# Sixteen routed experts: every token in every expert, or tokens sorted into tiles of 128 slots

### What does this kernel compute?

```python
def ffn(x):                      # x: 512 tokens x 512, after a layer norm
    logits = x @ gate_w.T        # 512 x 16
    probs = softmax(logits)
    topv, topi = top_k(probs, 4)
    topv = topv / sum(topv, -1)
    W = zeros((T, E)).at[arange(T)[:, None], topi].set(topv)   # weight of a token in an expert
    h = silu(einsum('th,eih->tei', x, w1))                     # w1, w2: 16 x 512 x 512
    routed = einsum('tei,ehi,te->th', h, w2, W)
    gate, up = split(x @ shared_gu.T, 2)
    shared = silu(gate) * up @ shared_down.T
    return routed + shared
```

### Which lines change?

Tokens go only through the four experts that the router picks. The 2048 pairs of token and expert are sorted by expert into 31 tiles of 128 slots in DRAM, each tile with one expert. 31 is the most that 2048 pairs can need; all 31 are always computed. Both slot buffers are filled with zeros during attention. After the router, VectorE and five small matmuls work out each pair's slot, GpSimd scatters the tokens to their slots with 16 indirect transfers, and each tile is loaded, transposed, multiplied by the expert's first weight, passed through silu, transposed and multiplied by the second one, in plain fp32 and without a split. Weights stand in a ring of four experts; TensorE reads from a table into a register which expert a tile has. The results are stored in slots, GpSimd gathers each token's four rows in 16 more indirect transfers, and VectorE adds them with their weights. The router's products move ahead of the shared expert's. In the diff lines are left out: the old experts' code, which stands above, the set-up of constants and buffers, and renamed buffers.

```diff
+TILES = (T * TOPK + NEXP * (P - 1)) // P
+RINGW = 4
+FULL = T // P
+AHEADX = 3
...
+    slot_x = nc.dram_tensor("slot_x", (TILES * P, D), F32, kind="Internal").ap()
+    slot_y = nc.dram_tensor("slot_y", (TILES * P, D), F32, kind="Internal").ap()
...
+                def empty_slots(rows_of_slots, h):
+                    eng.wait_ge(const_c, 10)
+                    eng.wait_ge(st_ready, PAIRS * h + 1)
+                    for j in range(0, TILES, 8):
+                        n = min(8, TILES - j)
+                        eng.dma_start(rows_of_slots[j * P:(j + n) * P, :].rearrange("(j p) n -> p j n", p=P),
+                                      xd[:, 0, 0:1, :].to_broadcast([P, n, T])).then_inc(s_empty, 16)
...
+                    if has_next and not has_next2:
+                        empty_slots(slot_y, h)
                     if not has_next:
+                        eng.wait_ge(s_empty, 2 * 16 * len(range(0, TILES, 8)))
...
+                empty_slots(slot_x, 1)
...
+                eng.wait_ge(pool_added, POOL_ADDS)
+                eng.memset(xd[:, 0, 0, :], 0.0).then_inc(const_c, 1)
+                eng.wait_ge(const_c, 10)
...
+            HBANK, YBANK, HTBANK, XTBANK = (0, 5), (1, 2), (3, 4), (6, 7)
+            UBANK = (4, 5, 6, 0)
+            SHARED = 1
+            SMALL = 7
+            returned = (gate, y, XN, AH)
...
-                with eng.Fori(0, NEXP - 2) as e:
-                    split_load(eng, e * 2 + NS + 3, rows(w1T[e + 2, :, :]), (NS + 3) % 2)
-                    split_load(eng, e * 2 + NS + 4, rows(w2T[e + 1, :, :]), NS % 2)
-                split_load(eng, 2 * (NEXP - 2) + NS + 3, rows(w2T[NEXP - 1, :, :]), (NS + 3) % 2)
+                def load_expert(e):
+                    for n, w in enumerate((w1T, w2T)):
+                        eng.dma_start(ring[:, e % RINGW, n, :].rearrange("p (k n) -> p k n", n=D), rows(w[e, :, :]))\
+                           .then_inc(s_expert[e % RINGW], 16)
+                eng.wait_ge(pe_out, OUT_Q)
+                load_expert(0)
+                eng.wait_ge(pool_bl, NS)
+                load_expert(1)
+                eng.wait_ge(pe_out, OUT_G)
+                load_expert(2)
+                eng.wait_ge(pe_out, OUT_U)
+                load_expert(3)
+                eng.wait_ge(dve_table, 2)
+                for e in range(RINGW, NEXP):
+                    done = eng.value_load(table[0:1, TILES + e - RINGW:TILES + e - RINGW + 1], min_val=1, max_val=TILES)
+                    eng.wait_ge(pe_y, done)
+                    load_expert(e)
+                for j in range(TILES):
+                    eng.wait_ge(s_y[j % 2], 16 * (j // 2 + 1))
+                    eng.sem_inc(tile_stored, 1)
                 for t in range(TT):
-                    eng.wait_ge(dve_acc, TT * (NEXP - 1) + t + 1)
+                    eng.wait_ge(dve_acc, TT * (TOPK - 1) + t + 1)
                     eng.dma_start(out[t * P:(t + 1) * P, :], X[:, t, :]).then_inc(s_out, 16)
...
+                eng.wait_ge(dve_slots, 1)
+                for n in range(TT * TOPK):
+                    eng.indirect_dma_start(out=slot_x[:, :],
+                                           out_offset=bass.IndirectOffsetOnAxis(ap=slot_i[:, n:n + 1], axis=0),
+                                           in_=XN[:, n // TOPK, :], in_offset=None,
+                                           bounds_check=TILES * P - 1, oob_is_err=False).then_inc(s_sent, 16)
+                for e in range(NEXP):
+                    eng.wait_ge(s_expert[e % RINGW], 32 * (e // RINGW + 1))
+                    eng.sem_inc(expert_here, 1)
+                for n in range(TOPK):
+                    last = NEXP - TOPK + n
+                    done = eng.value_load(table[0:1, TILES + last:TILES + last + 1], min_val=1, max_val=TILES)
+                    eng.wait_ge(tile_stored, done)
+                    eng.sem_inc(return_open, 1)
+                    for t in range(TT):
+                        eng.indirect_dma_start(out=returned[n][:, t, :].bitcast(F32), out_offset=None, in_=slot_y[:, :],
+                                               in_offset=bass.IndirectOffsetOnAxis(
+                                                   ap=slot_i[:, t * TOPK + n:t * TOPK + n + 1], axis=0),
+                                               bounds_check=TILES * P - 1, oob_is_err=False).then_inc(s_back[n], 16)
...
+                    eng.activation(hh[:, m, :], y[:, m, :], ACT.Copy).then_inc(act_hs, 1)
+                def load_tokens(j):
+                    wait(eng, pe_xt, j - AHEADX + 1)
+                    eng.dma_start(xg[:, j % AHEADX, :], slot_x[j * P:(j + 1) * P, :]).then_inc(s_xg[j % AHEADX], 16)
+                def take_tokens(j):
+                    eng.wait_ge(pe_xt, j + 1)
+                    wait(eng, pe_h, j - AHEADX + 1)
+                    eng.activation(xt[:, j % AHEADX, :, :].rearrange("p k n -> p (k n)"), psum[:, XTBANK[j % 2], :],
+                                   ACT.Copy).then_inc(act_xt, 1)
+                def silu(j):
+                    eng.wait_ge(pe_h, j + 1)
+                    wait(eng, pe_ht, j - 1)
+                    eng.activation(hs[:, j % 2, :], psum[:, HBANK[j % 2], :], ACT.Silu).then_inc(act_h, 1)
+                def take_hidden(j):
+                    eng.wait_ge(pe_ht, j + 1)
+                    wait(eng, pe_y, j - 1)
+                    eng.activation(ht[:, j % 2, :, :].rearrange("p k n -> p (k n)"), psum[:, HTBANK[j % 2], :],
+                                   ACT.Copy).then_inc(act_ht, 1)
+                def take_output(j):
+                    eng.wait_ge(pe_y, j + 1)
+                    wait(eng, s_y[j % 2], 16 * (j // 2))
+                    eng.activation(ysb[:, j % 2, :], psum[:, YBANK[j % 2], :], ACT.Copy).then_inc(act_y, 1)
+                def store_output(j):
+                    eng.wait_ge(act_y, j + 1)
+                    eng.dma_start(slot_y[j * P:(j + 1) * P, :], ysb[:, j % 2, :]).then_inc(s_y[j % 2], 16)
+                eng.wait_ge(s_sent, 16 * TT * TOPK)
+                for j in range(AHEADX):
+                    load_tokens(j)
+                for j in range(2):
+                    take_tokens(j)
+                    load_tokens(AHEADX + j)
+                silu(0)
+                take_tokens(2)
+                load_tokens(AHEADX + 2)
+                take_hidden(0)
+                for j in range(TILES):
+                    if j + 1 < TILES:
+                        silu(j + 1)
+                    take_output(j)
+                    if j + 1 < TILES:
+                        take_hidden(j + 1)
+                    store_output(j)
+                    if j + AHEADX < TILES:
+                        take_tokens(j + AHEADX)
+                    if j + 2 * AHEADX < TILES:
+                        load_tokens(j + 2 * AHEADX)
...
-                h_, l_ = weights(SG)
-                for m in range(KT):
-                    product3(eng, psum[:, m, :], h_, l_, AH, AL, slice(m * P, (m + 1) * P),
-                             ready=(act_hi, dve_lo, 2 * KT) if m == 0 else None).then_inc(pe_out, 1)
                 eng.wait_ge(act_gh, 1)
                 eng.wait_ge(dve_gl, 1)
                 for t in range(TT):
-                    ins = product3(eng, psum[:, 7, t * NEXP:(t + 1) * NEXP], AH, AL, gh, gl, slice(t * P, (t + 1) * P))
+                    ins = product3(eng, psum[:, SMALL, t * NEXP:(t + 1) * NEXP], AH, AL, gh, gl,
+                                   slice(t * P, (t + 1) * P), ready=(act_hi, dve_lo, 2 * KT) if t == 0 else None)
                 ins.then_inc(pe_out, 1)
+                h_, l_ = weights(SG)
+                for m in range(KT):
+                    product3(eng, psum[:, m, :], h_, l_, AH, AL, slice(m * P, (m + 1) * P)).then_inc(pe_out, 1)
+                counts = psum[:, SMALL, 0:(TT + 1) * NEXP].rearrange("p (t e) -> p t e", e=NEXP)
+                eng.wait_ge(tables_set, 9)
+                eng.wait_ge(dve_chosen, 1)
+                eng.matmul(psum[:, SMALL, 0:(TT + 1) * NEXP], below[:, :], chosen[:, :, :].rearrange("p t e -> p (t e)"),
+                           start=True, stop=False)
+                for t in range(TT):
+                    ins = eng.matmul(counts[:, t + 1:TT + 1, :], all1[:, :],
+                                     chosen[:, t:t + 1, :].to_broadcast([P, TT - t, NEXP]),
+                                     start=False, stop=(t == TT - 1))
+                ins.then_inc(pe_placed, 1)
                 h_, l_ = weights(SU)
                 for m in range(KT):
...
+                    if UBANK[m] < KT:
+                        eng.wait_ge(act_sg, UBANK[m] + 1)
+                    product3(eng, psum[:, UBANK[m], :], h_, l_, AH, AL, slice(m * P, (m + 1) * P)).then_inc(pe_out, 1)
                 h_, l_ = weights(SD)
                 eng.wait_ge(dve_gu, KT)
                 for t in range(TT):
-                    product3(eng, psum[:, 4 + t, :], hh[1], hl[1], h_, l_, slice(t * P, (t + 1) * P),
```

(228 more changed lines are left out.)

61 lines of the change are left out of this document (20 added, 41 removed).

### What does the profiler show before the change?

How to read it: one execution, slowest core, us unless ns; L and a number is a source line. 1 busy time by engine, 2 the same in 40 slices (tenths; PEclk the granted TensorE clock), 3 DMA queues, 4 the chain that set the end, 5 groups by cost and what they waited for, 6 DMA issues and landing times. The chain is left out here.

```text
span 1791.5 us, 26043 instructions
## 1 busy us (share of the span) xinstructions
PE 1752.7 (98%) x8771; PEld 1147.3 (64%) x8771; DVE 1038.2 (58%) x1514; ACT 776.7 (43%) x853; POOL 982.9 (55%) x386
## 2 busy tenths in 40 slices
PE   8999999999999999999999999999879999999999
PEld 6788888875555455554555554554357888888887
DVE  5434444458777777777777777777964352222222
ACT  4222222205555655556555555556613333333331
POOL 3110000106888988889888898888935144444441
PEclk9999999999999999999999999999999999999999
DMA  8475555563333333342333423322023042222220
GB/s 271 155 255 189 191 190 189 188 204 92 92 86 88 81 91 93 83 97 70 91 96 80 103 64 94 97 72 77 24 87 107 25 133 97 94 94 94 94 70 24
DMA packets 106579, 197.89 MB, mean 110 GB/s; under 512 B 9424, under 2 KB 42192, under 8 KB 98720
## 3 DMA queue, kind: packets, MB, share of 16 engines
q1 hardware_dynamic: 55184, 143.53, 27.9%
q10 hardware_dynamic: 50976, 52.43, 8.5%
q0 software_dynamic: 368, 1.25, 0.2%
HBM read 139.76 MB, written 57.41 MB: 110 GB/s over the span
## 5 line engine op out<-in xcount | busy, mean ns | idle before, releaser
L799 POOL TENSOR_TENSOR pool_sum<-pool_sum,prob 128x1024 f32<-128x1024 f32 x304 | 729.4, 2399 | 59.3 <-ACT prob L832 32.6
L989 DVE TENSOR_REDUCE mx<-psum 128x1 f32<-128x512 f32 x968 | 606.3, 684 | 187.2 <-PE psum L888 185.4
L832 ACT ACTIVATE prob<-psum 128x1024 f32<-128x1024 f32 x512 | 505.3, 1024 | 345.1 <-PE psum L917 332.3
L888 PE MATMUL psum<-ks,qmax 96*128 96x512 f32 x968 | 372.4, 430 | 0.3
L900 PE MATMUL psum<-prob,vh 128*32 128x512 f32 x2048 | 335.7, 599 | 0.3 <-ACT prob L832 0.3
L917 PE MATMUL psum<-qexp,ks 98*128 98x512 f32 x1024 | 325.2, 400 | 8.3 <-ACT prob L832 8.3
L900 PE MATMUL psum<-prob,ones 128*32 128x512 f32 x704 | 332.9, 599 | 0.0
L1176 POOL TENSOR_TENSOR bl<-raw,bh 128x2048 fp32r<-128x2048 f32 x38 | 175.3, 4619 | 264.7 <-ACT bh L1172 264.7
L888 PEld LDWEIGHTS psum<-ks,qmax 96*128 96x128 f32 x968 | 181.4, 187 | 204.6 <-issue 120.9
L917 PEld LDWEIGHTS psum<-qexp,ks 98*128 98x128 f32 x1024 | 185.4, 189 | 52.5 <-ACT prob L832 19.0
L900 PEld LDWEIGHTS psum<-prob,vh 128*32 128x32 f32 x2048 | 75.9, 109 | 176.4 <-issue 123.3
(11 more groups left out here) (161 smaller groups left out, 2099.2 us busy)
## 6 DMA issues: line engine op xcount, KB each, us to landing
ks<-kh_scratch SPq DMA_DIRECT2D x120, 256.0 KB, 4.0
kh_scratch<-khi ACTq DMA_DIRECT2D x16, 1024.0 KB, 4.3
kl_scratch<-klo ACTq DMA_DIRECT2D x16, 1024.0 KB, 6.3
v_scratch<-vsb ACTq DMA_DIRECT2D x16, 1024.0 KB, 5.1
vh<-v_scratch SPq DMA_DIRECT2D x16, 1024.0 KB, 4.9
raw<-w1T_dram SPq DMA_DIRECT2D x16, 1024.0 KB, 5.1
raw<-w2T_dram SPq DMA_DIRECT2D x16, 1024.0 KB, 5.1
craw<-ctxT_dram SPq DMA_DIRECT2D x15, 1024.0 KB, 5.5
```

Of the source, the lines that this page charges most:

```text
L799: eng.tensor_tensor(pool_sum[u][:, :, :], so_far, pair, ALU.add).then_inc(pool_added, 1)
L832: eng.activation(prob[:, at:at + 2, :], psum[:, 2 * b:2 * b + 2, :], ACT.Exp)\
L888: ins = eng.matmul(psum[:, bank, :], qmax[n][0:3 * E, qt * P:(qt + 1) * P], ks[n][0:3 * E, kc * CH:(kc + 1) * CH], start=True, stop=True)
L989: ins = eng.tensor_reduce(mx[:, qt, kc:kc + 1], psum[:, RING[at[2]], :], AX.X, ALU.max)
```

### How fast was the old version?

| | before |
|---|---|
| time, median of 3 runs | 1793.12 us (1790.86 to 1794.0) |
| the profiled execution | 1793.35 us, span 1791.5 us |
| TensorE matmul busy | 1752.7 us, 98% of the span |
| VectorE, ScalarE, GpSimd busy | 1038.2, 776.7, 982.9 us |
| DMA | 197.89 MB, mean 110 GB/s |
| granted TensorE clock, mean | 0.993 |

### What happened to the run time?

Change in run time: -5.3%.

| | before | after |
|---|---|---|
| time, median | 1791.99 us (4 runs, 1790.7 to 1794.0) | 1700.39 us (4 runs, 1697.88 to 1701.36) |
| ratio, 95% interval | | 0.9472 (0.9449 to 0.9494) |
| the profiled execution | 1793.35 us, span 1791.5 | 1700.81 us, span 1699.1 |
| TensorE matmul busy | 1752.7 us | 1649.5 us |
| DMA | 197.89 MB, 110 GB/s | 238.88 MB, 141 GB/s |

The kernel is 5.3% faster. The median of before is that of the three runs above and one more. The groups of the page after show what took the place of the split products: 31 tiles x 4 matmuls are 124 for each product, and again each plain fp32 matmul leaves two records, 248. The records follow each other every 0.43 us.

A forecast was written before the change was run, and what follows sets the result against it. The prediction took TensorE to bound the last stage: tiles start near 1442 us, 31 tiles take 264, final copy and stores 6, giving span 1712 and time about 1714 us, range 1690 to 1748.

The forecast's parts named there:

- The price of a matmul, read from attention: Attention's plain fp32 products: two records 0.42 us apart per matmul, so 0.85 us each; transposes there take 0.12 us.
- The price of a tile: Expert tiles on TensorE: eight fp32 matmuls 6.8 us, eight transposes 1.0, plus 0.7 estimated; 8.5 us, 264 for 31.
- the allowance: In each expert tile: 0.7 us added for register reads and waits, an estimate without a row.
- The start of the tiles: Between router and experts: router's products start at 1391.6, serial work follows, and tiles start near 1442 us.
- These three forecasts: Ahead of the tiles, estimated: sorting on VectorE 15 us, sixteen scatters about 25, loading the first tile with transposes some 5.
- some 10 us were to stick out: Ahead of the tiles: TensorE's shared expert, 144 matmuls in 34 us, covers the serial work except some 10 us.
- The end: After the last tile: the final copy and stores take about 6 us.
- Gathers hide behind empty tiles: In the tile loop: gathers follow the last filled tile and hide behind empty ones; no separate time added.
- TensorE stopping for each register read, the way to a slower kernel: In the tile loop: TensorE doesn't run ahead of register reads, 12 us a tile, 1822 us; slower had chance 0.07.

### Why was the prediction right, and which terms were off?

The forecast was 1714 us, faster; measured 1700.39.

**The main cause** is the number of blocks that TensorE multiplies: 16 experts x 4 groups of 128 tokens are 64 blocks, and after the change there are 31. At 24 fp32r matmuls of 0.23 us a block took TensorE 5.5 us, all of them some 353 us; a tile takes 7.75 us, all of them 240. Of these 113 us, 97 are left between the layer norm and TensorE's end, since the tiles need sorting, loading, filling and draining around them. The number format works against the gain. With plain fp32 alone, all tokens in all experts, the kernel took 1877.6 us; with sorted tiles on top of that it took 1700.39, so sorting, with all that it needs, is worth 177 us in that format. With three fp32r matmuls a product the kernel took 1793.02 us with all tokens and 1658.26 with sorted tiles (a stand-in that multiplies the same operands three times and makes no low parts), 135 us. Going from three products to plain fp32 costs 84.6 us on 64 blocks and 42.1 us on 31.

| time, us | three fp32r matmuls | plain fp32 |
|---|---|---|
| all tokens in all experts | 1793.02 | 1877.6 |
| 31 sorted tiles | 1658.26 | 1700.39 |

**The price of a matmul, read from attention: right, with one step left unsaid.** The prediction took a plain fp32 matmul of 512 columns at two records of 0.42 us, and transposes at 0.12 us. The tiles show 0.86 and 0.11 us. But the row of attention counts three records in each step of 0.43 us, as the code places three matmuls with 32 columns of weights side by side there. That one matmul with all 128 columns takes a step as long was assumed without a row; the changed kernel shows it.

**The price of a tile: too high by the one term that had no row.** The forecast was 8.5 us, of which 0.7 were an allowance for reading the expert's number into a register and for waits. The chain of work shows 7.74 to 7.75 us and no gap, so the allowance should have been zero: 264 us for 31 tiles became 240. This is the step that made the forecast too long.

**The start of the tiles: 1442 forecast, 1446.9 measured.** Sorting on VectorE took 17.2 us from the logits to the slots (1402.18 to 1419.35; forecast 15), 4.6 of them a wait for TensorE's counts. From the first scatter to the first tile's load it was 23.9 us (1420.24 to 1444.1; forecast 25), and from there to the first product 4.6 us (forecast 5). These three forecasts had no row behind them, so that each came out within some 2 us is partly luck. Nor do the terms that it names add up to the forecast: 1391.6 + 15 + 25 + 5 is 1436.6, and about 5 us are left to 1442. The router's own products, which the sum doesn't price, belong there. These 48 narrow matmuls took 10.1 us (1392.08 to 1402.18), because the granted clock was 0.50 in 8.3 of them; at the distance of 0.11 us that they had at the full clock, these 39 matmuls would have taken 4 us less. As forecast, most of the new serial chain is covered by the shared expert's products: some 10 us were to stick out, and 6.1 do, from the end of these products to the first transposes (1440.79 to 1446.92; 3.8 us of filler, matmuls whose results nobody uses, and 2.3 of waiting). With one scatter in place of sixteen the kernel gained 4.4 us within the last stage.

**Filling and draining the row of tiles** was not in the sum: 244.9 us for work of 240, 5.0 more. The first tile's first product took 5.0 us, not 3.44, at a granted clock of 0.70 after a wait, the first tiles wait for their copies, and so does the last one (1.25 us).

**The end: 6 us forecast, 7.3 measured,** as the last store and then the output's stores follow TensorE one after the other: SyncE counts all 31 tiles before it stores any output.

The terms together: -24 + 5 + 5 + 1 = -13 us, from a forecast span of 1712 to 1699.1.

**Gathers hide behind empty tiles: right.** With this input 25 tiles hold tokens. The last adds end 1663.2 us into the profiled run, 29 us before TensorE does. With the six empty tiles left out the kernel took 1665.22 us, 35 us less and not 6 x 7.74 = 46, because then the gathers are the end: 16.6 us pass after TensorE's last product, not 7.3. This is also what the kernel still pays for a tile count fixed at the worst case.

**TensorE stopping for each register read, the way to a slower kernel,** was priced at 12 us a tile and 1822 us. It did not come about: tiles follow each other at 7.75 us without a gap.

### What carries over to other kernels?

Price a sorted mixture of experts as tiles x TensorE time of one tile, with the number of tiles that the loop runs and not the number that is filled, and look for the price of the matmul in a part of the kernel that already uses the format, with the same number of weight columns or with the difference said. Serial work like sorting and scattering was cheap here because independent products stood beside it on TensorE: of 54.8 us ahead of the tiles 6.1 stuck out. Count only what sticks out, and give every product on the serial chain a row of its own, the narrow ones too. A tile count fixed at the worst case costs its empty tiles in full, less what their time hides.

### What did the runs show of the hardware that was not expected?

**The granted clock falls in a run of narrow matmuls, although TensorE is not idle.** The router's matmuls have 16 columns. Windows of the kernel after: the first 1.8 us of them, then the 13.3 us to their end and over the first products of the shared expert, then the rest of that.

```profile
1392.08:1393.87 1.79, 1.41 (x10) 1.23 (x10) 1.64 (x3) 1.77 (x3) 0.00 (x0) 0.93 0.28 102
1393.87:1407.20 13.33, 13.33 (x51) 12.27 (x52) 4.30 (x8) 2.05 (x5) 0.00 (x0) 0.50 0.01 1
1407.40:1427.90 20.50, 20.50 (x95) 16.70 (x93) 11.02 (x28) 4.29 (x7) 5.96 (x6) 1.00 0.45 167
```

TensorE is busy for all of the 13.33 us at a granted clock of 0.50, 1.2 of 2.4 GHz. Ahead of it lay the transposes of the layer norm, a pause of 1.2 us and the first narrow matmuls. The distance of two of these went from 0.11 to 0.21 us. In the kernel before the router came behind products of 512 columns; there the clock was 1.00 for 3.6 us of them (1402.9 to 1406.5) and then 0.50 too, from 1406.5 to 1413.2. So the router's move to the front did not create this loss. It doubled the time at half the clock, from 6.7 to 13.3 us, and put it on the chain that sorts the tokens. What in these matmuls lets the clock fall, no run here separates.

**A short wait costs twice here.** With sixteen scatters TensorE waited 2.3 us for the first tile, and the clock was 0.70 over its first product, 5.0 us (1448.69 to 1453.7). With one scatter it did not wait there, and the product took 3.5 us at 1.00. With 25 tiles, and with three fp32r matmuls a product, the wait was 2.65 and 2.4 us, and the clock over the first product 0.72 and 0.68.

**VectorE's operations with two operands in SBUF no longer stall.** In the kernel before, the router's `pr` and `cmp` ran beside GpSimd's split of a weight (1426.17 to 1435.38) and took 4.49 and 5.54 us:

```profile
1426.40 4.49 DVE L1439 TENSOR_TENSOR pr<-pe,t 128x64 f32<-128x64 f32 x1
1430.91 5.54 DVE L1443 TENSOR_TENSOR cmp<-pr 128x1024 f32<-128x1024 f32 x1
```

In the kernel after GpSimd is idle there, and the same two take 0.23 and 1.23 us:

```profile
1403.64 0.23 DVE L1614 TENSOR_TENSOR pr<-pe,t 128x64 f32<-128x64 f32 x1
1403.90 1.23 DVE L1618 TENSOR_TENSOR cmp<-pr 128x1024 f32<-128x1024 f32 x1
```

The Trainium skill, SBUF — State Buffer, section SBUF: two separate sides, says that VectorE and GpSimd share one pair of ports under an exclusive lock. The two traces agree: GpSimd's split is two operations of 4.6 us, `pr` ends 0.1 us after the first of them and `cmp` 1.1 us after the second, and neither is stalled without them. No run here took the split away alone.

**An indirect transfer of 128 rows** occupies GpSimd for about 1.0 us, the next follows 0.3 us later, and the data land in a median of 4.5 us (the sixteen scatters of the kernel after).
